# Moving a DRAM-to-DRAM weight copy, and cutting it by columns, in a linear-attention layer

### What is the reference?

```python
x = L0_attn_x                      # (4, 2048, 2048) f32
xn = _layernorm(x)
# attention: 16 heads of 128
Q = relu(xn Wq^T + bq) * decay;  K = relu(xn Wk^T + bk) * decay;  V = xn Wv^T + bv
KV = einsum('bhnd,bhne->bhde', K, V);  Ksum = K.sum(axis=2)
Z = 1.0 / (einsum('bhnd,bhd->bhn', Q, Ksum)[..., None] + EPS)
s = (einsum('bhnd,bhde->bhne', Q, KV) * Z) Wo^T + bo
# gate
out = einsum('bsk,ok->bso', layernorm(xn), sign(weight)) * max|weight| * gamma + beta
x = x + s * silu(out)
```

### Which lines change?

The copy of Wo is emitted after the Q projection's barrier and not in the third K/V group; it is cut into eight pieces of 256 columns (all 2048 rows) and not into eight pieces of 256 rows; each WcolO load names the piece that holds its columns; and the barriers leave out the semaphore wx.

```diff
         def barrier():
-            tgt = {s: P.cur(s) for s in SEMS}
+            tgt = {s: P.cur(s) for s in SEMS if s != "wx"}
             for eng in P.ENGS:
                 for s, n in tgt.items():
                     W(eng, s, n)
...
-        d_woc = None
         for dt in range(NDT):
...
                 load_q(0)
                 load_q(1)
                 load_q(2)
-                for j in range(8):
-                    rb = (D // 8) * j
-                    d_woc = dma("gpsimd", ap["woTb"][rb:rb + D // 8, :],
-                                ap["woT"][rb:rb + D // 8, :], "wx")
...
         def load_wo(do):
             b = do % 3
             dWo[do] = wslice_dma("woTb", WcolO[b], do * 128, 128, osem[b],
-                                 deps=wo_r[b].users + [d_woc], eng="sync")
+                                 deps=wo_r[b].users + [d_wocs[do // 2]], eng="sync")
...
                 load_q(dq + 3)
         barrier()
         esq_q_done = True
+        d_wocs = []
+        for j in range(KC // 2):
+            cb = 256 * j
+            d_wocs.append(dma("gpsimd", ap["woTb"][:, cb:cb + 256],
+                              ap["woT"][:, cb:cb + 256], "wx"))
```

### What does the profiler show before the change?

One profiled execution on the slowest core, in us unless ns is written; L12 is line 12 of the kernel. 1 busy time (PEld: TensorE's weight loads), 2 busy tenths in 40 slices (PEclk: granted clock), 3 DMA queues, 4 the chain that ended last, 5 costly groups with the idle time before them and its releaser, 6 DMA issues.

```text
span 1477.7 us, 15673 instructions; the slowest of 8 cores (1458.7 to 1477.7 us)
## 1 busy us (share of the span) xinstructions
PE 980.9 (66%) x4433; PEld 428.2 (29%) x4433; DVE 311.1 (21%) x609; ACT 256.7 (17%) x391; POOL 235.1 (16%) x274
## 2 busy tenths in 40 slices
PE   0000733338999995000799999999974458995798
PEld 0000311113434442000344444444432223442343
DVE  0355104110010001000000000040027654550443
ACT  1222101111111110000111111112122322327000
POOL 2000503330047005800000000014424000000000
PEclk9999976658999998555899999999975559997799
DMA  9311690000080007299000000037800025440775
GB/s 152 93 57 43 86 143 1 1 0 1 1 115 0 1 1 114 25 114 112 19 1 1 1 1 1 1 56 73 77 10 2 1 60 155 142 115 16 209 231 185
DMA packets 141680, 89.26 MB, mean 60 GB/s; under 512 B 71536, under 2 KB 137248, under 8 KB 141344
## 3 DMA queue, kind: packets, MB, share of 16 engines
q0 software_dynamic: 59712, 37.77, 21.6%
q1 hardware_dynamic: 75360, 37.91, 9.0%
q10 hardware_dynamic: 6528, 12.58, 2.9%
HBM read 117.60 MB, written 16.79 MB: 91 GB/s over the span
## 4 chain that ended last, share of the span: by engine, by line
PE 58%; another core or an unknown queue 9%; DMA 9%; DVE 8%; ACT 5%; issue 5%; POOL 4%; SPq 1%; DVEq 1%; ACTq 0%; POOLq 0%
PE pb L667 15%; PE pb L686 15%; PE pb L796 8%; PE pb L912 7%; PE pb L970 6%; DMA xf<-xq 4%; DMA xbf<-xoq 3%; POOL s L583 3%; DVE otile L866 2%; ACT gRaw L955 2%; DVE s L372 1%; PE pb L672 1%; PE pb L691 1%; PE pb L646 1%
## 5 line engine op out<-in xcount | busy, mean ns | idle before, releaser
L667 PE MATMUL pb<-WkB,xbf 128*128 128x512 bf16 x1024 | 243.7, 393 | 0.1
L686 PE MATMUL pb<-WvB,xbf 128*128 128x512 bf16 x1024 | 235.0, 383 | 0.0
L667 PEld LDWEIGHTS pb<-WkB,xbf 128*128 128x128 bf16 x1024 | 100.1, 101 | 120.3 <-issue 21.2
L970 PE MATMUL pb<-outT,WcolO 128*128 128x512 bf16 x512 | 118.6, 397 | 21.3 <-DVE outF L977 13.9
L686 PEld LDWEIGHTS pb<-WvB,xbf 128*128 128x128 bf16 x1024 | 95.5, 98 | 122.8 <-issue 18.6
L912 PE MATMUL pb<-xn2T,SgB 128*128 128x512 bf16 x512 | 115.0, 389 | 9.5 <-ACT SgB L901 9.5
L678 ACT ACTIVATE Ktile<-pb,grd 128x512 bf16<-128x512 f32 x64 | 44.0, 687 | 432.2 <-PE pb L672 432.2
L796 PE MATMUL pb<-xn_own,Wcol 128*128 128x512 bf16 x512 | 112.1, 382 | 2.1 <-DVE KVbf L724 2.1
L672 PE MATMUL pb<-krhs,lhsT 2*128 2x512 bf16 x64 | 24.8, 387 | 132.1 <-DMA woTb<-woT 132.1
L179 POOL DMA_DIRECT2D Wcol<-wqT x64 | 47.6, 769 | 401.4 <-DVE rows_o L749 354.2
L486 DVE CAST krhs<-pb 1x512 bf16<-1x512 f32 x4 | 2.7, 679 | 477.4 <-PE pb L480 477.4
(11 more groups left out here) (103 smaller groups left out, 775.9 us busy)
## 6 DMA issues: line engine op xcount, KB each, us to landing
WsB<-wsT SPq DMA_DIRECT2D x64, 256.0 KB, 3.8
WkB<-wkT POOLq DMA_DIRECT2D x16, 512.0 KB, 12.8
WvB<-wvT POOLq DMA_DIRECT2D x16, 512.0 KB, 23.0
Wcol<-wqT POOLq DMA_DIRECT2D x64, 128.0 KB, 3.9
woTb<-woT POOLq DMA_DIRECT2D x8, 1024.0 KB, 52.9
WcolO<-woTb SPq DMA_DIRECT2D x64, 128.0 KB, 5.3
xres<-xT ACTq DMA_DIRECT2D x16, 512.0 KB, 5.6
yT<-outF SPq DMA_DIRECT2D x16, 512.0 KB, 5.4
```

The lines of the kernel that those rows point to most:

```text
L667: te(lambda E, kc=kc, kb=kb, tc=tc, p=p: E.matmul(out=pb[kb][:, 0:DTILE], lhsT=xbf[:, kc * SEQ + tc * 128:kc * SEQ + tc * 128 + 128], rhs= ...
L686: te(lambda E, kc=kc, vb=vb, tc=tc, p=p: E.matmul(out=pb[vb][:, 0:DTILE], lhsT=xbf[:, kc * SEQ + tc * 128:kc * SEQ + tc * 128 + 128], rhs= ...
L970: dP = te(lambda E, kc=kc, bi=bi, b3=b3, tt=tt: E.matmul(out=pb[bi][:, 0:NT], lhsT=WcolO[b3][:, kc * 128:(kc + 1) * 128], rhs=outT[:, kc * ...
```

### How long did it take before?

| | us |
|---|---|
| median of 3 runs | 1478.06 (1475.82 to 1478.72) |
| profiled execution | 1479.29 |
| its span, slowest core | 1477.7 (cores 1458.7 to 1477.7) |
| TensorE matmul busy | 980.9 (66%) |
| VectorE busy | 311.1 (21%) |
| ScalarE busy | 256.7 (17%) |
| GpSimd busy | 235.1 (16%) |

### What did the forecast say?

The prediction took TensorE to bound the kernel until about 1207 us wherever its operands are there. It summed 1478 - 132 - 3 = 1343 us, with a little for the narrower copy and DVE 1345 us, range 1335 to 1372.

### What happened to the run time?

Faster: a run takes 9.1% less time than it did.

The changed kernel took 1343.1 us (median of 8 runs, 1340.54 to 1343.94) beside 1477.82 us for the kernel before (8 runs): a ratio of 0.909, 95% interval 0.908 to 0.910, or 134.7 us less. In some executions the cores of one die are granted a lower clock and take longer; the times here leave these out (in the experiments, one of 1395.77 us with whole rows and one of 1415.81 us with the barriers waiting).

The account below looks back on a forecast made before the run.

Parts of the forecast that it names:

- The main cause: Third K/V group: the K bias matmul waits 132.07 us for the woT copy through shared wx; removing this saves 132 us.
- The restart: V matmuls behind the pause in the third K/V group, 6.54 us against 3.63 us one tile later, regain about 3 us.
- the estimate: Attention stage: the moved 8.4 MB copy takes 57 to 77 us, perhaps 10 us more for issuing.
- the feared slowness of 512-byte writes: Attention stage: DRAM writes at a third of the rate, copy over 250 us, kernel about 1490 us; slower 0.03.
- landing by about 1185 us: Attention stage: the moved copy should land by then in the old time scale, before 1207 us.
- One term: Attention stage: issuing the copy costs perhaps 10 us; GpSimd has slack, with 28 us of work in 122.
- The 2 us allowed for the narrower copy and VectorE: Closing allowance in the sum: a little for the narrower copy and DVE, taking 1343 us to 1345 us.
- One sentence of it: Until about 1207 us, TensorE bounds the kernel wherever its operands are there.
- The road to a slower kernel: Behind the attention stage: each microsecond the copy lands after 1207 us is added, through SyncE's queue; slower 0.03.

### Why was the prediction right?

It said 1345 us, 1335 to 1372 us; the kernel took 1343.1 us. The mechanism was the one that it named. Taken point by point:

**The main cause is a wait for a shared count.** In the kernel before, the matmul that adds the bias rows to K in the third of four column groups stood 132.07 us behind the copy of Wo, whose data it does not use: the bias rows and the copy counted on one semaphore, and the wait took the count with the copies in it. The prediction put the whole gain there. With nothing changed but a separate semaphore for the copy, in its old place and in whole rows, the kernel took 1346.51 us beside 1482.91 us for the kernel before on that chip, a ratio of 0.9076 (interval 0.9056 to 0.9097); the full change came to 0.909 (0.908 to 0.910). So the move, the column cut and the barrier that no longer waits for the copy gave no gain that these runs can tell from nothing. The diff looks like a change of schedule; it acts as the removal of a false dependency.

Two rows of the kernel before split the wait (start us, us, instructions):

```profile
572.15 5.74 PE L667 MATMUL pb<-WkB,xbf 128*128 128x512 bf16 x16
```

```profile
627.08 4.08 POOL L167 DMA_DIRECT2D woTb<-woT  x8
```

TensorE stops at 577.9 us, and the copy's first piece is issued only at 627.08 us, behind other work in GpSimd's order. So about 49 of the 132 us went by before the copy began, and about 83 us are the copy itself: the shared count made TensorE wait for everything in front of the copy too.

**The traffic itself was never the cost.** Left beside the third group with its own semaphore, the copy filled the DMA engines (share 0.99) for 85 us while TensorE was busy 83.72 of those 85 us at the upper clock, as long as in a stretch without the copy (83.79 of 85 us). The Trainium skill says the same in "SBUF — State Buffer", section "Who interferes with whom": DMA does not contend with a compute engine. The trace agrees, but tests it only in part: that section is about access to SBUF, and this copy runs from DRAM to DRAM. The weights of the third and fourth groups had landed by about 585 us, before the copy was issued at 628.77 us, and so nothing the third group needed had to queue behind the copy.

**The restart was sized rightly.** The prediction added 3 us for the V matmuls behind the pause. On the slowest core they went from 6.54 us, at a granted clock of 0.54 (710 to 717 us), to 3.63 us, at 1.00 (576 to 580 us): 2.9 us. 132.1 + 2.9 = 135.0 us, and 134.7 us was measured between the medians. That they agree within 1 us is partly luck: over the eight cores of the kernel before, the wait is 129.9 to 132.7 us and these matmuls take 4.9 to 6.5 us.

**The copy fits in its new place, near the top of the estimate.** Predicted were 57 to 77 us (8.4 MB at 146 and at 109 GB/s) and some 10 us of issuing. It took 81 us from the first issue to the last landing, at 111 GB/s while full, and ended about 36 us before the attention stage did. The 146 GB/s of the loads into SBUF were not reached. Whole rows at the same place took 76 us, so the feared slowness of 512-byte writes, a third of the rate and over 250 us, did not come. The prediction's landing by about 1185 us, in the time scale of before, is about 8 us later than its own sum gives (the stage starts at 1090 us, and 1090 + 77 + 10 = 1177 us at most); measured, in that scale, it was about 1171 us.

**One term was too small, without effect.** The prediction gave the issues about 10 us of GpSimd's time. GpSimd was held for 71.9 us, from 952.83 to 1024.74 us, since the eighth piece was not issued until the seventh had landed. With pieces of whole rows at the same place the eight issues took 3.96 us, GpSimd's other work began 64 us earlier, and the kernel was no faster (ratio 0.9083). So the slack absorbed the hold: the stage lasts 117 us, and GpSimd has about 28 us of other work in it. The 2 us allowed for the narrower copy and VectorE did not show: from the end of the Q projection to SyncE's first issue behind the stage it was 117.8 us before (1089.86 to 1207.63 us) and 117.1 us after (952.77 to 1069.91 us).

**One sentence of it is too wide, without effect.** The prediction opens with TensorE bounding the kernel until about 1207 us wherever its operands are there. In the attention stage, which ends there, VectorE is the busiest engine (79 of 122 us, TensorE 56). The sum does not rest on this.

**The road to a slower kernel exists, but was 36 us away.** The prediction said that each microsecond by which the copy lands behind the attention stage is added, since all loads of converted Wo wait for all of it and stand in SyncE's queue in front of feed-forward weights. With the copy issued behind that stage, it landed 82 us late, the feed-forward matmuls waited 82.5 us more for their weights, and the kernel took 1427.76 us in one execution. To eat up the 36 us that were free and then the 135 us of gain, the copy would have had to take about 250 us, three times as long; it took 81 us, beside 83 us in the kernel before.

### What carries over to other kernels?

When an engine waits for a transfer that it does not read, look first at the semaphore: a wait on a shared count asks for everything emitted on it so far, and a semaphore of its own may be worth as much as a new schedule (here all of 9%). Before moving a transfer, find the work that stands behind it in the same queue, because that sets the price of landing late, not the moment at which the data is used. The Trainium skill ("DMA: Bandwidth & Descriptors", section "Why a DMA increments its semaphore by 16 and not by 1") asks for one semaphore per transfer in flight so that a count cannot be met by the wrong transfer; here each wait asked for all that had been emitted, so the shared count was safe, and it cost 132 us. No run here shows a count met by the wrong transfer.

### What did the runs show of the hardware that was not expected?

GpSimd's queue held the eighth of eight column pieces (2048 rows each) for 63.75 us, until the seventh had landed, and GpSimd did no other work meanwhile; on the other seven cores the hold was 60.4 to 63.4 us. It was held alike where VectorE was nearly idle (64.3 us), and not at all with the same bytes in 256 whole rows to a piece, so neither the bytes nor VectorE cause it. What the queue counts, and how much of it may be in flight, was not measured. The Trainium skill ("DMA: Bandwidth & Descriptors", section "Anatomy of one DMA — SWDGE (gpsimd) path") says that many descriptors can be emitted before the incremental cost shows up: the trace agrees only in part. Seven issues took about 1.0 us each, beside 0.5 us for a piece of whole rows, and the eighth was held.

While GpSimd worked on xn2T, some of VectorE's steps beside it were slower: its last step on xn2T, which scales and shifts it (L830), took 2.17 us twice in that time, and 0.55 us the other six times. Held back by 64 us, this overlap moved to a later part of the stage, whose length stayed about the same (117.8 us before, 117.1 us after).
